# Making the first eight state-space kernels alone, issuing the bulk loads from ScalarE's queue, and folding the layer-1 weights in single matmuls

### Which function is being tuned?

```python
def _L0_cond_ref(u, log_dt, C, log_A_real, A_imag, D, length):      # u = x, 32 channels, length 512
    K = 2.0 * einsum('hn,hnl->hl', Ct, exp(dtA[:, :, None] * arange(L))).real   # 32 kernels of 512
    y = irfft(rfft(u, n=2*L) * rfft(K, n=2*L)[None])[..., :L] + u * D[:, None]  # causal convolution
    return y * mask
def _L0_ffn_ref(x, gamma, beta, w1, b1, w3, b3):      # int8 fake-quantized rows of x and of w1, w3
    h = gelu(_dyn_quant_linear(_layernorm(x, gamma, beta), w1, b1))
    return _dyn_quant_linear(h, w3, b3)
def _L1_cond_ref(x, language_ids, W, Wr, A, B): ...   # dense W plus top-2 of 8 low-rank experts
def _L1_ffn_ref(x, pos_masks, neg_masks, bits, scale):
    return x @ (einsum('k,koi->oi', 2.0 ** bits, pos_masks - neg_masks) / scale).T
...
x = x + _L0_ffn_ref(_L0_cond_ref(x, ...), ...)
x = x + _L1_ffn_ref(_L1_cond_ref(x, ...), ...)
x = x + _L2_ffn_ref(_L2_cond_ref(x, ...), ...)        # adapters gathered by token, 8 experts
x = x + _L3_ffn_ref(_L3_cond_ref(x, ...), ...)
```

### Which lines change?

The heads are split into the first eight, which chunk 0 needs, and the other 24. For the first eight the angles, magnitudes and factors are computed first, multiplied, written and read back; the other 24 follow between chunk 0's rows, in two more groups, and their magnitude product is made by GpSimd. The loads of w1, the masks, Wc1, w3, the rows, Bl1, A1T, WrT and A2T are issued from ScalarE's queue, ahead of ScalarE's first activation, and SyncE keeps the small ones, the adapters and x. The 16 adapter groups are done in two halves, with `w2` between them. `m1` and `bw`, which were four matmuls in a row, are issued one at a time between the steps of chunk 0. Some fp32 passes over the angles are merged, and the low halves of the gathered adapter rows move behind the gates in the first `pair`. The `first` flag is renamed `opening`.

```diff
+        ORDER = (0, 2, 4, 6, 8, 10, 12, 14, 1, 3, 5, 7, 9, 11, 13, 15)
+        KB = ((YB[0], 0, 8), (U, 8, 24), (U, 24, 32))
...
-            for i in range(2):
-                half = slice(16 * i, 16 * i + 16)
-                sp.dma_start(planes[:, 0, half], masks_p[:, half]).then_inc(sem["masks"][i], 16)
-                sp.dma_start(planes[:, 1, half], masks_n[:, half]).then_inc(sem["masks"][i], 16)
-            sp.dma_start(w1n, w1.rearrange(kp, p=128)).then_inc(ld["w1"], 16)
-            sp.dma_start(wcn, Wc1.rearrange(kp, p=128)).then_inc(ld["wcn"], 16)
             load_x(0, first=True)
-            sp.dma_start(w3n, w3.rearrange(kp, p=128)).then_inc(ld["w3"], 16)
-            for i, dst in enumerate((gam, bet, bb1)):
-                sp.dma_start(dst[:, :], rows[i:i + 1, :].to_broadcast([128, D])).then_inc(ld["rows"], 16)
-            sp.dma_start(bl1, Bl1.rearrange(kp, p=128)).then_inc(ld["bl1"], 16)
-            sp.dma_start(a1s, A1T.rearrange(kp, p=128)).then_inc(ld["a1"], 16)
-            sp.dma_start(Wrf[:, :, :], WrT.rearrange(kp, p=128)).then_inc(ld["wr"], 16)
-            sp.dma_start(a2s, A2T.rearrange(kp, p=128)).then_inc(ld["a2"], 16)
...
-            sp.wait_ge(sem["k_final"], 1)
-            sp.dma_start(ktoe[:, 0:D].rearrange("h (q r) -> q h r", r=RN), Ksb).then_inc(sem["kd_written"], 16)
+
+            def write_kernels(heads, n, done):
+                sp.wait_ge(sem["k_final"], n)
+                sp.dma_start(ktoe[heads, 0:D].rearrange("h (q r) -> q h r", r=RN), Ksb[:, heads]).then_inc(done, 16)
+
+            write_kernels(first, 1, sem["kd_written"])
             sp.wait_ge(sem["kd_written"], 32)
-            load_toeplitz(0, (0, 1), first=True)
+            load_toeplitz(0, range(NJ), first=True)
...
+            G.tensor_tensor(MAG[:, rest], bc(aa[:, rest], [128, T - HC, 64], 2),
+                            bc(cst[:, C_M:C_M + 64], [128, T - HC, 64], 1), ALU.mult).then_inc(sem["mag_ready"], 1)
...
+            for j in range(NJ):
+                bias_of(0, j)
+                for g in (2 * j, 2 * j + 1):
+                    pl.indirect_dma_start(bgs[:, g], None, Bs, bass.IndirectOffsetOnAxis(ap=bidx[:, g:g + 1], axis=0)
+                                          ).then_inc(sem["bg_gathered"], 16)
...
             act.wait_ge(ld["cst"], 16)
+            act.dma_start(w1n, w1.rearrange(kp, p=128)).then_inc(ld["w1"], 16)
+            for i in range(2):
+                half = slice(16 * i, 16 * i + 16)
+                act.dma_start(planes[:, 0, half], masks_p[:, half]).then_inc(sem["masks"][i], 16)
+                act.dma_start(planes[:, 1, half], masks_n[:, half]).then_inc(sem["masks"][i], 16)
+            act.dma_start(wcn, Wc1.rearrange(kp, p=128)).then_inc(ld["wcn"], 16)
+            act.dma_start(w3n, w3.rearrange(kp, p=128)).then_inc(ld["w3"], 16)
+            for i, dst in enumerate((gam, bet, bb1)):
+                act.dma_start(dst[:, :], rows[i:i + 1, :].to_broadcast([128, D])).then_inc(ld["rows"], 16)
+            act.dma_start(bl1, Bl1.rearrange(kp, p=128)).then_inc(ld["bl1"], 16)
+            act.dma_start(a1s, A1T.rearrange(kp, p=128)).then_inc(ld["a1"], 16)
+            act.dma_start(Wrf[:, :, :], WrT.rearrange(kp, p=128)).then_inc(ld["wr"], 16)
+            act.dma_start(a2s, A2T.rearrange(kp, p=128)).then_inc(ld["a2"], 16)
             act.wait_ge(sem["kargs"], 1)
             A(tt, aa, ACT.Tanh, scale=-0.5).then_inc(sem["expm1"], 1)
 
+            def decays(n, heads):
+                act.wait_ge(sem["mag_first"] if n == 0 else sem["mag_ready"], 1)
+                A(MAG[:, heads], MAG[:, heads], ACT.Exp, scale=-1.0).then_inc(sem["mag_exp"], 1)
+
+            def waves(n, heads):
+                act.wait_ge(sem["big_args"], n + 1)
+                A(ANG[:, heads], ANG[:, heads], ACT.Sin, scale=-TWO_PI).then_inc(sem["big_sine"], 1)
+
+            decays(0, first)
             act.wait_ge(ld["asn"], 16)
-            A(asn, asn, Cp, scale=SW).then_inc(sem["scaled_up"], 1)
-            act.wait_ge(sem["scaled_up"], 1)
-            A(asn16[:, 0], asn, Cp).then_inc(sem["as_hi"], 1)
-            act.wait_ge(sem["mag_ready"], 1)
-            A(MAG, MAG, ACT.Exp, scale=-1.0).then_inc(sem["mag_exp"], 1)
+            A(asn16[:, 0], asn, Cp, scale=SW).then_inc(sem["as_hi"], 1)
+            decays(1, rest)
             act.wait_ge(sem["sin_args"], 1)
             A(sarg, sarg, ACT.Sin, scale=TWO_PI).then_inc(sem["sines"], 1)
-
-            def adapters(m):
-
-                act.wait_ge(sem["ag_ps"], m + 1)
+            waves(0, first)
...
-            for m in range(4):
-                adapters(m)
-            act.wait_ge(sem["big_args"], 1)
-            A(ANG, ANG, ACT.Sin, scale=TWO_PI).then_inc(sem["big_sine"], 1)
+            for n in range(8):
+                adapters(n)
+
...
+            def kernels(i):
+                bank, h0, h1 = KB[i]
+                act.wait_ge(sem["k_ready"], i + 1)
+                A(Ksb[:, h0:h1, :], bank[0:QN, 0:RN * (h1 - h0)].rearrange("p (h r) -> p h r", r=RN), Cp, scale=2.0
+                  ).then_inc(sem["k_copied"], 1)
+
+            kernels(0)
+            rounded_weight(0)
             act.wait_ge(sem["w2_bits"], 1)
             for i in range(KD):
                 act.wait_ge(sem["w2_ps"], i + 1)
                 A(W2T[:, i, :], ZB[i][:, :], Cp, scale=rscl).then_inc(sem["w2_ready"], 1)
-
-            for i in range(2):
-                act.wait_ge(sem["k_ready"], i + 1)
-                A(Ksb[:, 16 * i:16 * i + 16, :], YB[i][0:QN, :].rearrange("p (h r) -> p h r", h=16), Cp, scale=2.0
-                  ).then_inc(sem["k_copied"], 1)
-            rounded_weight(0)
+            for n in range(8, 16):
+                adapters(n)
             integer_weight(0)
+            waves(1, rest)
+            rounded_weight(1)
             act.wait_ge(sem["sw_ps"], 1)
             A(sw1[:, :], U[:, :], Cp).then_inc(sem["sw_row"], 1)
-            rounded_weight(1)
-            integer_weight(1)
...
-            TT(MAG, bc(aa, [128, T, 64], 2), bc(cst[:, C_M:C_M + 64], [128, T, 64], 1), Mu).then_inc(sem["mag_ready"], 1)
-
+            TT(MAG[:, first], bc(aa[:, first], [128, HC, 64], 2), bc(cst[:, C_M:C_M + 64], [128, HC, 64], 1), Mu
+               ).then_inc(sem["mag_first"], 1)
+
+            def angles(heads, n):
+
+                link(TT(ANG[:, heads], bc(th[:, heads], [128, n, 64], 2), bc(cst[:, C_M:C_M + 64], [128, n, 64], 1), Mu))
+                step(TS(ANG[:, heads, 0:RN], ANG[:, heads, 0:RN], cst[:, C_PH:C_PH + 1], None, A))
+                link(TS(ANG[:, heads, RN:RN + QN], ANG[:, heads, RN:RN + QN], 0.25, None, A))
+                link(TS(RND[:, heads], ANG[:, heads], MAGIC, None, A))
+                STT(ANG[:, heads], RND[:, heads], MAGIC, ANG[:, heads], Su, Su).then_inc(sem["big_args"], 1)
+
+            def factors(i, heads, n):
+                v.wait_ge(sem["mag_exp"], i + 1)
+                v.wait_ge(sem["big_sine"], i + 1)
+                link(TT(MAG[:, heads], MAG[:, heads], ANG[:, heads], Mu))
+                step(TT(Gq[:, heads], MAG[:, heads, 32:48], bc(P2[:, heads], [128, n, QN], 2), Mu))
+                link(TT(Gt[:, heads], MAG[:, heads, 48:64], bc(Q2[:, heads], [128, n, QN], 2), Mu))
+                TT(Gq[:, heads], Gq[:, heads], Gt[:, heads], A).then_inc(sem["s4_factors"], 1)
+
+            def kernel_skip(i, heads):
+                v.wait_ge(sem["k_copied"], 1 + 2 * i)
+                STT(Ksb[:, heads, RN - 1], prm[0:QN, S_D + heads.start:S_D + heads.stop], cst[0:QN, C_DQ:C_DQ + 1],
+                    Ksb[:, heads, RN - 1], Mu, A).then_inc(sem["k_final"], 1)
+
+            angles(first, HC)
...
+            factors(0, first, HC)
+            v.wait_ge(sem["as_hi"], 1)
+            STT(asn16[:, 1], asn, SW, asn16[:, 0], Mu, Su).then_inc(sem["as_lo"], 1)
+            kernel_skip(0, first)
...
+            angles(rest, T - HC)
             clipped_weight(0)
...
-                    w_lo(2), adapter_rows_lo()
+            def pair(c, cn, with_next=True, opening=False):
+
+                if opening:
+                    w_lo(2), adapter_rows_lo(0, 3)
                 if not with_next:
                     scaled_lora()
                 gates(c)
-                if first:
-                    w_lo(3), w_lo(4)
+                if opening:
+                    adapter_rows_lo(3, 5)
...
+                if opening:
+                    adapter_rows_lo(5, HC), w_lo(4)
...
-            masked(0, 0), masked(0, 1)
-            clipped_weight(1)
-            norm(0, 0), masked(0, 2), norm(0, 1), clip1(0, 0)
-            dq1(0, 0), masked(0, 3), norm(0, 2), clip1(0, 1), norm(0, 3), dq1(0, 1), scaled(0, 0)
-            clip1(0, 2), scaled(0, 1), dq1(0, 2), clip1(0, 3), scaled(0, 2), dq1(0, 3)
+            masked(0, 0), masked(0, 1), norm(0, 0)
+            factors(1, rest, T - HC)
+            masked(0, 2), norm(0, 1), clip1(0, 0), masked(0, 3), dq1(0, 0), norm(0, 2), clip1(0, 1), scaled(0, 0), dq1(0, 1), norm(0, 3)
```

(236 more changed lines are left out.)

48 lines of the change are left out of this document (10 added, 38 removed).

### What does the profiler show before the change?

How to read it: one execution, slowest core, us unless ns; L and a number is a source line. 1 busy time by engine, 2 the same in 40 slices (tenths; PEclk the granted TensorE clock), 3 DMA queues, 4 the chain that set the end, 5 groups by cost and what they waited for, 6 DMA issues and landing times.

```text
span 479.9 us, 8275 instructions
## 1 busy us (share of the span) xinstructions
PE 420.7 (88%) x3293; PEld 229.3 (48%) x3304; DVE 337.8 (70%) x743; ACT 178.7 (37%) x279; POOL 60.8 (13%) x76
## 2 busy tenths in 40 slices
PE   0285694879799899999999999999998999999996
PEld 0264341345356355545655454655544555355553
DVE  7995277698998857789886688976788843433342
ACT  2688033247244463222545302276232143211110
POOL 0006022300020210011040001125720000000000
PEclk9998697899999999999999999999999999999999
DMA  7996730052220000222000111001030000011212
GB/s 269 406 310 175 228 131 0 0 202 84 89 87 3 2 0 14 76 87 89 1 2 1 44 64 68 0 0 49 14 113 1 1 1 1 0 45 75 80 68 87
DMA packets 18847, 35.62 MB, mean 74 GB/s; under 512 B 2784, under 2 KB 4864, under 8 KB 18176
## 3 DMA queue, kind: packets, MB, share of 16 engines
q1 hardware_dynamic: 17664, 32.84, 19.5%
q0 software_dynamic: 1152, 2.36, 1.8%
HBM read 30.92 MB, written 4.28 MB: 73 GB/s over the span
## 4 chain that ended last, share of the span: by engine, by line
PE 68%; DVE 21%; issue 5%; ACT 5%; DMA 0%; DVEq 0%; ACTq 0%
PE out L1061 31%; PE row L1061 8%; PE row L1155 7%; PE misc L1061 6%; PE out L1054 5%; PE row L1054 5%; DVE mid L788 2%; DVE mid L789 2%; DVE mid L899 2%; PE turned L1054 2%; DVE qT L761 1%; PE misc L1054 1%; ACT mid L461 1%; DVE BG L986 1%; PE out L1092 1%
## 5 line engine op out<-in xcount | busy, mean ns | idle before, releaser
L442 ACT ACTIVATE row_tiles<-row_tiles,cst,small 128x512 f32<-128x512 f32 x32 | 25.9, 809 | 61.4 <-DVE small L743 61.4
L1061 PE MATMUL out<-mid,M 128*128 128x512 f16 x192 | 44.3, 380 | 2.8 <-DVE mid L808 2.4
L1155 PE MATMUL row<-toeplitz,x_in_chunk 128*64 128x512 f32 (+3 forms) x256 | 38.8, 459 | 7.8 <-issue 7.8
L1061 PE MATMUL row<-row_tiles,X 128*128 128x512 f16 x192 | 44.4, 380 | 1.1 <-DVE X L904 1.1
L1061 PE MATMUL out<-mid,Wf 128*128 128x512 f16 x192 | 43.7, 379 | 0.0
L1061 PE MATMUL out<-mid,Wc 128*128 128x512 f16 x192 | 43.3, 380 | 0.4 <-DVE mid L852 0.4
L1061 PE MATMUL out<-Wqk,mid 128*128 128x512 f16 x192 | 43.1, 379 | 0.2 <-DVE mid L872 0.2
L1038 DVE SCALAR_TENSOR_TENSOR toeplitz<-row,toeplitz 128x512 f16<-128x512 f32 x16 | 11.1, 692 | 37.0 <-ACT toeplitz L580 37.0
L1155 PEld LDWEIGHTS row<-toeplitz,x_in_chunk 128*64 128x64 f32 x256 | 18.3, 144 | 29.2 <-issue 27.1
L338 POOL TENSOR_TENSOR row_tiles<-row_tiles,b_row 128x512 f32<-128x512 f32 x16 | 20.7, 1296 | 87.0 <-DVE row_tiles L778 87.0
L1061 PEld LDWEIGHTS out<-mid,M 128*128 128x128 f16 x192 | 17.8, 98 | 27.0 <-DVE mid L808 5.7
(11 more groups left out here) (252 smaller groups left out, 783.0 us busy)
## 6 DMA issues: line engine op xcount, KB each, us to landing
toeplitz<-s_kernels SPq DMA_DIRECT2D x16, 512.0 KB, 3.5
x_in_chunk<-xT SPq DMA_DIRECT2D x16, 256.0 KB, 3.1
out<-mid SPq DMA_DIRECT2D x16, 256.0 KB, 2.4
mid<-masks_p SPq DMA_DIRECT2D x2, 1024.0 KB, 11.4
mid<-masks_n SPq DMA_DIRECT2D x2, 1024.0 KB, 13.0
X<-w SPq DMA_DIRECT2D x2, 1024.0 KB, 14.4
Wf<-AsN SPq DMA_DIRECT2D x1, 1024.0 KB, 7.8
X<-Wc SPq DMA_DIRECT2D x1, 1024.0 KB, 18.4
```

The source lines that it names most:

```text
L442: A(YM[:, j, :], YM[:, j, :], Id, bias=magic, scale=scale[:, j:j + 1]).then_inc(done, 1)
L1061: last = P.matmul(o, lhsT(a), rhs(b), start=start and n == 0, stop=stop and n == NP)
L1155: last = P.matmul(YB[j % 2][64 * s:64 * s + 64, 0:D - 128 * k], xTc[:, k, n:n + B], toep[:, j % 2, s, 128 * k:D], start=k == 0, stop=k == ...
```

### How long did it take before?

| | before |
|---|---|
| median of three runs | 484.26 us |
| the three runs | 484.26, 482.53, 485.26 us |
| the profiled execution, its time and its span | 481.65 us, 479.9 us |
| mean granted TensorE clock | 0.975 |
| TensorE matmul busy | 420.7 us (88%) |
| VectorE busy | 337.8 us (70%) |
| ScalarE busy | 178.7 us (37%) |
| GpSimd busy | 60.8 us (13%) |
| DMA moved | 35.62 MB, mean 74 GB/s |

### Did it help?

New time over old: 1.0277, so slower.

| | before | changed |
|---|---|---|
| median | 483.50 us | 497.18 us |
| lowest to highest | 482.53 to 485.26 us | 495.94 to 498.02 us |
| ratio to before, 95% interval | 1 | 1.0277 (1.0236 to 1.0317) |
| span of the profiled execution | 479.9 us | 495.2 us |
| ScalarE's first tanh | 7.38 us | 32.60 us |

The medians are of four runs each; the 484.26 us above were the median of three. The kernel is slower by 2.8%, 13.7 us. The profiled executions differ by 15.3 us, which can be followed through the stages: 10.05 us are lost ahead of the first convolution, 1.34 us come back up to the first pair (55.50 us instead of 56.84), the first pair costs 4.15 us more (87.46 instead of 83.31), and the two passes of the loop 1.04 us more each; 0.36 us follow after the loop.

The account below looks back on a forecast made before the run. Up to about 110 us, setup chains through ScalarE, VectorE and loads bind, not TensorE. Convolution 6 us later, first pair about 3 us back, interleaving and factors about equal: +3 us, 487.5 us, range 470 to 494.

Parts of the forecast that it names:

- The wait of 7.80 us for the Toeplitz tiles: Before the first convolution on TensorE: making eight heads alone brings the tiles early, so this 7.80 us wait goes.
- ScalarE's new list: ScalarE's work from first tanh to first convolution: estimated at 30 us, against 35.7 us from tanh to last drain before.
- The wait of 4.71 us on ScalarE: Wait inside ScalarE's old list, before its last drain at 43.07 us: the halved order removes it.
- ScalarE is held until about 28 us: Setup: issuing bulk loads before its tanh holds ScalarE to about 28 us, not 7.38; first convolution about 58, 6 later.
- Interleaving and the second group of factors cancel: Finer interleaving of folding matmuls gains about 2 us; second factors on VectorE between chunk 0's rows take about as much.
- Moving five low halves behind the gates: First pair: moving five of eight low halves, 4.81 us together, behind the gates gives about 3 us back.
- the steady part is not touched: Behind chunk 0: the steady part fills TensorE and stays unchanged, so every microsecond of chunk 0's start moves the end.
- The rival: ScalarE's queue takes fourteen issues at 0.43 us each; tanh about 12 us, convolution 42, total 471; no own chance given.

### Why was the prediction right in direction and wrong in size?

It said 487.5 us with a range of 470 to 494, slower; 497.2 us was measured. The direction and the mechanism of the main cost were right; the loss was 13.7 us and not 3 us.

The main cause of the measured outcome is that ScalarE, which begins the chain that everything in the setup hangs on, issues fourteen bulk loads first and is held until 31.30 us. With the loads put back on SyncE the kernel takes 475.3 us, 21.9 us less; moved alone, in the kernel before, they cost 18.2 us. The Trainium skill, in "DMA: Bandwidth & Descriptors", section "Issuing engines are not separate DMA queues", says that issuing from several engines saves only the time of the sequencer that starts a DMA, which it calls usually small beside the DMA itself. By the first half of that the trace agrees: the fourteen issues end at 31.27 us on ScalarE's queue and at 30.92 us on SyncE's, and the last of the loads lands at 35.9 us and 36.2 us, hardly earlier for having a queue to themselves. By the second half it does not: one issue took 8.71 us, of 18.8 us from issue to landing, and all fourteen held ScalarE for 26.4 us.

That the late issues hold their issuer, and not the traffic, makes the loss is shown by a kernel with the first six loads on ScalarE and the other eight on SyncE: ScalarE is free at 8.54 us, and the time is 475.0 us with the same bytes. That a full queue makes the late issues long is a reading and was not isolated. It fits the landings in the changed kernel: when the issue of 8.71 us ends, at 21.20 us, three of the six loads ahead have landed (at about 15.9, 18.5 and 21.0 us), and the other three land at 23.4, 25.9 and 28.6 us.

Point by point:

- The wait of 7.80 us for the Toeplitz tiles goes. Right.
- From the tanh to the convolution ScalarE's new list takes 30 us. The number is right, 29.2 us (44.3 us before), but in part by luck. The wait of 4.71 us on ScalarE goes, as said, yet two others of 3.98 and 3.48 us stand there now. And while ScalarE was held, VectorE got the angles of the first heads done: with the loads back on SyncE, where it has to make them after the tanh, the same stretch takes 32.45 us (7.46 to 39.91 us), 1.90 us of it a wait for the tiles.
- ScalarE is held until about 28 us, and the list starts then. Right in kind, mis-sized: it is held until 31.30 us, and a table load of 1.28 us follows before the tanh at 32.60, 4.6 us later than in the sum. The rows of before had SyncE busy with the same issues until 30.92 us. With the 0.85 us that the list is shorter, the convolution comes at 61.75 us instead of 58 us, 3.75 us of the error.
- Interleaving and the second group of factors cancel between the first convolution and the first pair. Nearly right: that stretch is 1.34 us shorter.
- Moving five low halves behind the gates gives back 3 us in the first pair. This step failed. The first pair became 4.15 us longer, and the move of the low halves gave nothing: with the swap named below undone the first pair takes 84.24 us, and with the low halves (of the adapter rows and of two weights) put back too 83.30 us, as in the kernel before. With the low halves moved, TensorE's wait of 3.0 us for the gated low half does go, but its waits for the next chunk's rows grow from 1.6 to 5.0 us in the same pair.
- That the steady part is not touched. This failed as well, and it was an omission: in lines that the shortened diff leaves out, the change also puts the gated low half ahead of the next chunk's first masked row, in code that the loop runs. VectorE idles 2.91 us there instead of 1.37 us, a pass is 1.04 us longer, and with this one swap undone the kernel takes 491.8 us, 5.4 us less.

In sum, by the profiled executions, the time ahead of the first convolution is 3.75 us of the error, the first pair 7.15 us (4.15 us longer instead of 3 us shorter) and the loop 2.1 us, together 13.0 us, against which 1.3 us came back ahead of the pair. The medians show less, 9.7 us between 487.5 and 497.2 us: the profiled execution of the kernel before was 1.9 us below its median, and the forecast counted from 484.3 us.

The first pair's 4.15 us are all accounted for. Between the kernels with and without the swap lie 3.2 us: 1.5 us are longer waits, and about 1.7 us come from a stretch of 3.4 us in which TensorE's granted clock was at half; with the swap kept and the loads back on SyncE the clock stays full there, and the pair takes 85.78 us. The rest of the new order makes 0.9 us.

The rival, fourteen issues at 0.43 us each and 471 us in all, did not happen because the issues grow long behind the sixth. But its end is near what the rest of the change is worth: with the loads on SyncE and VectorE's old order at the head of the pair the kernel takes 470.8 us, about 13 us less than the kernel before. The change is thus a gain of some 13 us and two costs, of 22 and 5 us, that together are twice as large.

### What carries over to other kernels?

Count a DMA issue on a compute engine as work of that engine when it stands behind several large loads: before moving loads, read in the timeline how long the present issuer took for each and when it was done with all, and leave the long ones with an engine that has nothing else to do. A few loads ahead of the first activation are nearly free, here six of 1 MB; the ones behind them are not. And read every line of a reordering that lies inside a loop: an operation that stood in front of a wait was filling it.

### What did the runs show of the hardware that was not expected?

The time of one issue did not go with the size of the load: in the changed kernel a 256 KB load took 8.71 us to issue and the next one of the same size 0.46 us.

While GpSimd made its product over 24 heads, a VectorE product took several times as long. GpSimd's ran for 3.03 us, and the VectorE product of 128x512 that began 0.33 us behind it took 3.25 us; one of the same shape just before had taken 0.68 us. Whether GpSimd was slowed too no run shows, and no run has VectorE's product at this place without GpSimd's. In the changed kernel it lies under the hold and costs nothing there. With the loads back on SyncE the same product, again 3.25 us, stands on the chain of work that ended last, so the 13 us that the rest of the change is worth hold it as a cost.

```profile
7.46 0.68 DVE L663 TENSOR_TENSOR Wc<-row_tiles,cst 128x512 f32<-128x512 f32 x1
...
7.73 3.03 POOL L341 TENSOR_TENSOR Wc<-row_tiles,cst 128x1536 f32<-128x1536 f32 x1 [7.29 <-DVE row_tiles L660]
...
8.06 3.25 DVE L668 TENSOR_TENSOR Wqk<-row_tiles,cst 128x512 f32<-128x512 f32 x1
```
